# Three parts of queries and keys in memory instead of six combinations

**Profile.** The page is one execution under the profiler, slowest core; times in us unless marked ns, Lnnn a source line. Parts: engine busy times, 40 slices in busy tenths (PEclk is TensorE's granted clock), DMA queues, the critical chain, the costliest instruction groups (busy, mean ns, idle before and its releaser), DMA issues. The chain is left out here.

```text
span 1801.0 us, 36070 instructions
## 1 busy us (share of the span) xinstructions
PE 1412.6 (78%) x10454; PEld 786.2 (44%) x10454; DVE 1288.5 (72%) x6089; ACT 1029.3 (57%) x1509; POOL 1043.7 (58%) x1002
## 2 busy tenths in 40 slices
PE   6787755887453888888888888888888888259998
PEld 3454533675321444444444444444444444125555
DVE  2444434444776999999999999999999996325542
ACT  1232220343012899999999999999999997011111
POOL 0122221113133888998989989889989888234400
PEclk8898885999665899999999999999999999669999
DMA  5666675563225122222222222222222221221200
GB/s 165 184 211 212 189 217 109 132 133 96 96 93 157 32 55 54 54 54 55 53 54 54 54 54 54 54 54 55 58 56 55 55 55 67 103 93 61 102 8 16
DMA packets 240641, 158.15 MB, mean 88 GB/s; under 512 B 145591, under 2 KB 206653, under 8 KB 239933
## 3 DMA queue, kind: packets, MB, share of 16 engines
q1 hardware_dynamic: 240446, 155.95, 32.1%
HBM read 85.38 MB, written 70.53 MB: 87 GB/s over the span
## 5 line engine op out<-in xcount | busy, mean ns | idle before, releaser
L1070 DVE MAX8 cand<-S 128x8 f32<-128x101 f32 (+1 forms) x4096 | 761.9, 248 | 12.3 <-DVEq L1130 8.4
L1186 ACT ACTIVATE W<-psB 128x512 f32<-128x512 f32 (+1 forms) x832 | 467.9, 638 | 71.7 <-PE psB L1259 70.2
L1025 POOL TENSOR_SCALAR N<-S,next 128x1601 bf16<-128x1601 f32 x256 | 411.9, 1609 | 42.7 <-DVE next L1091 22.8
L1029 POOL TENSOR_SCALAR N<-N 128x1601 bf16<-128x1601 bf16 x256 | 390.9, 1527 | 49.2 <-POOL N L1025 39.6
L1168 ACT COPY S<-psS 128x1601 f32<-128x1601 f32 x256 | 389.8, 1523 | 42.0 <-PE psS L1234 30.7
L1256 PE MATMUL psB<-Q,K 99*128 99x512 bf16 (+1 forms) x832 | 320.2, 385 | 31.6 <-POOL N L1029 25.6
L1259 PE MATMUL psB<-negbig,N 128*128 128x128 bf16 (+1 forms) x3328 | 323.0, 219 | 0.0
L1234 PE MATMUL psS<-K,Q 96*128 96x512 bf16 (+1 forms) x1024 | 223.3, 341 | 114.0 <-ACT S L1168 96.6
L1259 PEld LDWEIGHTS psB<-negbig,N 128*128 128x128 bf16 (+1 forms) x3328 | 259.7, 99 | 99.5 <-issue 1.1
L1272 PE MATMUL psO<-W,VO 128*32 128x512 f32 x1536 | 205.4, 607 | 0.7 <-ACT W L1186 0.7
L368 POOL TENSOR_TENSOR Pt<-R,Pt 128x512 bf16<-128x512 f32 (+1 forms) x56 | 58.8, 1049 | 205.6 <-DVE Pt L362 205.6
(11 more groups left out here) (121 smaller groups left out, 1905.2 us busy)
## 6 DMA issues: line engine op xcount, KB each, us to landing
K<-kc_d SPq DMA_DIRECT2D x64, 300.2 KB, 3.0
oc_d<-OL SPq DMA_DIRECT2D x256, 64.0 KB
odd<-oc_d SPq DMA_DIRECT2D x24, 512.0 KB, 4.5
kc_d<-Pt SPq DMA_DIRECT2D x24, 384.0 KB, 3.8
vc_d<-vhc SPq DMA_DIRECT2D x4, 1664.0 KB, 7.0
VO<-vc_d SPq DMA_DIRECT2D x64, 104.0 KB, 3.5
cs<-in_ctx_dram SPq DMA_DIRECT2D x4, 1536.0 KB
kc_d<-Pt SPq DMA_DIRECT2D x24, 256.0 KB, 4.1
```

The source lines that it names most:

```text
L1025: nc.gpsimd.tensor_scalar(N[r][w][:, 0:LC], S[r][w][:, 0:LC], -1.0, next8[r][:, w, 7:8], ALU.mult, ALU.add).then_inc(s_half, 1)
L1029: nc.gpsimd.tensor_scalar(N[r][w][:, 0:LC], N[r][w][:, 0:LC], FAR, 0.0, ALU.min, ALU.max).then_inc(s_pick, 1)
L1070: run = nc.vector.max(cand[:, w, 8 * c:8 * c + 8], S[r][w][:, c * RUN:min(LC, (c + 1) * RUN)])
L1186: nc.scalar.activation(W[0:rows[kt], slot(k, kt), :], psB[bank(k, j)][0:rows[kt], :], ACT.Exp).then_inc(s_e, 1)
```

**Timings so far.**

| | us |
|---|---|
| median of 3 runs | 1801.54 (1795.81 to 1802.66) |
| the profiled execution's own time | 1802.79 |
| its span in the profile | 1801.0 |
| VectorE busy | 1288.5 (72%) |
| TensorE matmul busy | 1412.6 (78%) |
| DMA bytes moved | 158.15 MB, mean 88 GB/s |

**Task.**

```python
m = silu(mod) @ w_ada + b_ada              # nine shifts, scales and gates
h = _ln(x) * (1 + sc_msa) + sh_msa
h = _self_attn(h, w_qkv, b_qkv, w_so, b_so)        # softmax(q k / 4) v in windows
x = x + h * g_msa
h = _ln(x) * (1 + sc_mca) + sh_mca
h = _topk_cross_attn(h, context, w_q, b_q, w_kv, b_kv, w_co, b_co)   # top 16 of 1601 keys
x = x + h * g_mca
h = _ln(x) * (1 + sc_mlp) + sh_mlp
x = x + _swiglu(h, w_m1, b_m1, w_m2, b_m2) * g_mlp
```

**Modification.** Memory holds the three parts alone (`PARTS` in place of `COMBO`, part outermost). A store of a split tile writes each part once, in three transfers of one part each; before, three transfers of three, two and one parts wrote six. A load fills the six combinations with three transfers for the keys and three for the queries, of 48, 32 and 16 rows; before, one transfer of 96 rows each. With the values that makes seven transfers for a group or unit in place of three. The rows of a combination are now ordered by part and then by dimension.

```diff
-        qs_d = nc.dram_tensor("qs_d", [U * HD, COMBO, L], BF16)
-        ks_d = nc.dram_tensor("ks_d", [U * HD, COMBO, L], BF16)
+        qs_d = nc.dram_tensor("qs_d", [PARTS, HD, U, L], BF16)
+        ks_d = nc.dram_tensor("ks_d", [PARTS, HD, U, L], BF16)
-        qc_d = nc.dram_tensor("qc_d", [U * HD, COMBO, L], BF16)
-        kc_d = nc.dram_tensor("kc_d", [U * HD, COMBO, LC], BF16)
+        qc_d = nc.dram_tensor("qc_d", [PARTS, U * HD, L], BF16)
+        kc_d = nc.dram_tensor("kc_d", [PARTS, U * HD, LC], BF16)
...
-            for c, m in ((0, 3), (3, 2), (5, 1)):
-                a = 0 if up else PARTS - m
-                sp.dma_start(dram[bass.ds(b * C + chunk * P, P), c:c + m, c0:c0 + n],
-                             t["Pt"][j % 2][:, a:a + m, 0:n]).then_inc(t["parted"][j % 2], 16)
+            for a in range(PARTS):
+                sp.dma_start(rows_of(dram, a, b, chunk)[:, :, c0:c0 + n],
+                             t["Pt"][j % 2][:, a, 0:n]).then_inc(t["parted"][j % 2], 16)
+
+        def self_rows(dram, a, b, chunk):
+
+            return dram[a, :, bass.ds(b * HEADS + chunk * (P // HD), P // HD), :].rearrange("d u l -> u d l")
+
+        def context_rows(dram, a, b, chunk):
+
+            return dram[a, bass.ds(b * C + chunk * P, P), :].rearrange("(o r) l -> o r l", o=1)
+
+        def combinations(up):
+
+            return [(c, m, 0 if up else PARTS - m) for c, m in ((0, 3), (3, 2), (5, 1))]
...
-            LOADS = 3
+            LOADS = 7
...
-                    rows = bass.ds(g * (G * HD), G * HD)
-                    for dst, src in ((K[k], ks_d), (Q[k], qs_d)):
-                        sp.dma_start(dst[0:KROWS, :].rearrange("r (u l) -> r u l", l=L),
-                                     src[rows, :, :].rearrange("(u d) c l -> (d c) u l", d=HD)).then_inc(s_ld[k], 16)
+                    for dst, src, up in ((K[k], ks_d, False), (Q[k], qs_d, True)):
+                        for c, m, a in combinations(up):
+                            sp.dma_start(dst[c * HD:(c + m) * HD, :].rearrange("r (u l) -> r u l", l=L),
+                                         src[a:a + m, :, bass.ds(g * G, G), :].rearrange("a d u l -> (a d) u l")
+                                         ).then_inc(s_ld[k], 16)
...
-                        for dst, src in ((K[k], kc_d), (Q[k], qc_d)):
-                            sp.dma_start(dst[0:KROWS, :],
-                                         src[bass.ds(u * HD, HD), :, :].rearrange("d c l -> (d c) l")
-                                         ).then_inc(s_ld[k], 16)
+                        for dst, src, up in ((K[k], kc_d, False), (Q[k], qc_d, True)):
+                            for c, m, a in combinations(up):
+                                sp.dma_start(dst[c * HD:(c + m) * HD, :], src[a:a + m, bass.ds(u * HD, HD), :]
+                                             ).then_inc(s_ld[k], 16)
```

More of the change, by code:

```diff
@@ L368, in split_pool, with split_sync @@
             nc.gpsimd.tensor_tensor(Pt[:, last, 0:n], R[:, 0:n], Pt[:, 1, 0:n], ALU.subtract).then_inc(t["part3"], 1)
-        def split_sync(sp, t, b, J, j, n, dram, chunk, c0, up):
+        def split_sync(sp, t, b, J, j, n, dram, chunk, c0, rows_of):
             sp.wait_ge(t["part3"], at(J * b + j + 1))
             sp.sem_inc(s_held, 1)
-            for c, m in ((0, 3), (3, 2), (5, 1)):
-                a = 0 if up else PARTS - m
-                sp.dma_start(dram[bass.ds(b * C + chunk * P, P), c:c + m, c0:c0 + n],
-                             t["Pt"][j % 2][:, a:a + m, 0:n]).then_inc(t["parted"][j % 2], 16)
+            for a in range(PARTS):
[7 more added lines that the diff above has]
+            return [(c, m, 0 if up else PARTS - m) for c, m in ((0, 3), (3, 2), (5, 1))]
         def add_buffers(s):
@@ L476, in body @@
                     for j in range(JC):
-                        split_sync(sp, f, b, J, j, width[j], kc_d, j % KC, (j // KC) * GT * P, False)
+                        split_sync(sp, f, b, J, j, width[j], kc_d, j % KC, (j // KC) * GT * P, context_rows)
                     sp.wait_ge(s_vc, at(NV * b + NK))
@@ L482, in body @@
                     for j in range(JC, J):
-                        split_sync(sp, f, b, J, j, L, qs_d if isq[j] else ks_d, j % KC, 0, isq[j])
+                        split_sync(sp, f, b, J, j, L, qs_d if isq[j] else ks_d, j % KC, 0, self_rows)
                     sp.wait_ge(s_vc, at(NV * (b + 1)))
@@ L1340, in _ @@
                     for j in range(J):
-                        split_sync(sp, f, b, J, j, L, qc_d, j, 0, True)
+                        split_sync(sp, f, b, J, j, L, qc_d, j, 0, context_rows)
                 for b in range(B - 2, B):
                     for j in range(J):
-                        split_sync(sp, f, b, J, j, L, qc_d, j, 0, True)
+                        split_sync(sp, f, b, J, j, L, qc_d, j, 0, context_rows)
                 for k in range(2):
```

**After the run.** Faster: a run takes 0.64% less time than it did.

The kernel takes 1788.69 us (median of 4 runs, 1785.53 to 1789.83) beside 1800.8 us for the kernel before (median of 4, timed in the same session): a ratio of 0.9936, with a 95% interval of 0.9915 to 0.9956. That is faster by 12 us, half of what was forecast. The profiled execution took 1788.37 us, its span is 1786.6 us.

A forecast was written before the change was run, and what follows sets the result against it. The prediction took the projection stage's loop of split, store and landing to set its pace: 24 rounds times 1.1 us is 26 us, taken as 24, with nothing from self-attention or cross-attention, giving 1777 us, range 1752 to 1799.

The forecast's parts named there:

- a loop of split, store and landing sets the pace of the projection stage: Projection stage: no engine is full; VectorE's first cast waits for stores to land, 92.7 us in all.
- the bytes add 1.1 us to a landing: Projection stage: halving each store round's bytes saves about 1.1 us in each of 24 rounds, 26 us, taken as 24.
- with as many issues: Projection stage: each store round falls from 768 KB to 384 KB while the number of store issues stays the same.
- TensorE would take over as the limit: Projection stage: where TensorE becomes the limit some of the 26 us gain is lost, leaving 24 us.
- self-attention would not feel seven loads for three: Self-attention: four more issues of some 0.4 us put the last load 1.7 us later, inside the gap before the scores.
- nothing would come of the loads in cross-attention: Cross-attention: VectorE is busy for 723 of 750 us and loads are fetched units ahead, so no change in time.

**Why the gain came out at half.**

The kernel became 12.1 us faster (1800.8 to 1788.69 us, ratio 0.9936, 0.9915 to 0.9956) where 24 us were forecast. The main cause of the gain is the halved store traffic of the context's keys: with the layout changed for the cross-attention tensors alone, the kernel fell by 17.2 us (1795.85 to 1778.68 us in one session, ratio 0.9901), and its projection stage from 216.0 to 188.7 us. What took part of it back is the new row order of self-attention's queries and keys: with the layout changed for these alone, fewer bytes are stored and the kernel is 5.0 us slower (ratio 1.0026, 1.0014 to 1.0037). A late start of cross-attention, some 3 us, lies within the 17.2 us. Stage times here run from the first cast to the last store's issue, in one profiled execution of each kernel, and may be off by some us between sessions.

- That a loop of split, store and landing sets the pace of the projection stage, since VectorE may write a buffer only when its stores have landed: right. With four buffers in place of two, and nothing else changed, the stage of the kernel before fell from 216.0 to 164.7 us, and the cast's wait for stores from 92.7 to 19.8 us.
- That the bytes add 1.1 us to a landing (the time from a store's issue until its data are there), over 24 rounds of two tiles 26 us, of which 24 would be left: mis-sized in both of its parts. The 1.1 us came from the median and the best landing of all stores together (3.2 and 2.1 us). The context's stores alone landed in 3.8 to 4.1 us at the median, and in 1.9 with half the bytes, so their 16 rounds had some 2 us each to gain; they gave 27.3 us of stage, 1.7 a round. The 8 rounds of self-attention's tiles, which the sum had gaining 8.8 us, cost 5.0 us where they alone were changed, and some 6 us on top of the context's change (ratio 0.9936 against 0.9901; 8.8 us of stage).
- The step that failed is "with as many issues": it took a store with half the bytes, in the same number of transfers, for one that lands sooner wherever its rows lie. Part outermost, then dimension, then unit puts the 128 rows of a tile in memory as eight groups of sixteen, at two strides. One such store took 616 ns to issue at the median in place of 338, and moved with the DMA engines at a share of 0.48 in place of 0.94. In the tile followed, a buffer came back 4.62 us after the first issue in place of 3.41, with half the bytes. With the three parts side by side in evenly spaced rows, at the same bytes, the issue took 332 ns, the share went up to 1.00, the buffer came back after 2.78 us, and the stage took 187.5 us in place of 197.5: the kernel's ratio was 0.9885 in place of 0.9936.
- That TensorE would take over as the limit and cost some of the gain: not the reason here. TensorE was busy for 64.5 of 80 us after the change, at a granted clock of 0.85 in place of 0.86. It came near full (77.0 of 80) only with four buffers and half the bytes together.
- That self-attention would not feel seven loads for three: right, 155.1 us before and 155.5 after. The last load is issued 1.9 us later, where 1.7 was forecast (four issues of 0.4 us would be 1.6).
- That nothing would come of the loads in cross-attention: right for its steady part, where VectorE is busy for 721 of 750 us, and wrong for its first unit, which nothing is fetched ahead of. Its scores started 3.4 us after VectorE's memsets ended, in place of 0.1. Loading the values first left 2.8 us of that and did not change the time (ratio 0.9937). The DMA engines were at 0.37 in that stretch, in place of 0.94.

The terms of the two profiled executions: 18.5 us from the stage, less 3.3 at the start of cross-attention, less 1.5 by which the first cast was later in this execution, ahead of all that was changed, leave 13.7 of the 14.4 us between the profiled spans; the other 0.7 is spread over the rest.

Two things stay open. How the cost of the stores in two strides divides between their longer issue and their slower moving is not shown, since evenly spaced rows mended both at once. And that the cross-attention loads are slow because blocks of rows that do not join keep them on few engines is inferred from the engines' share, not shown by a run; issuing seven loads also took 4.71 us in place of 1.52 for three.

**What to carry to other kernels.**

When a layout in memory is changed to move fewer bytes, write down the address pattern of every transfer that touches it: the same count of transfers with fewer bytes can be slower if the rows of one tile no longer lie at one stride, and a trace shows it in the issue time of the transfer and in the DMA engines' share while the transfer runs. Where a wait for landings sets the pace, try the buffers before the bytes: four in place of two gave 43 us here (1795.85 to 1752.56), the layout 12. The two helped together (ratio 0.9688): with four buffers alone the DMA engines were at 1.00 of their time over 80 us of the stage, and halving the bytes brought them to 0.68.

**What the runs showed of the hardware.**

A store of 128 rows of 1 KB took 332 to 371 ns to issue at the median where the rows were evenly spaced, and 606 to 616 ns where they lay as eight groups of sixteen at two strides. While the latter moved, the DMA engines' share stayed at 0.48 (140 GB/s) over 5.5 us; evenly spaced stores of the same size brought it to 1.00 (344 GB/s) in the quarters of a microsecond that they filled. With four buffers in the kernel before, stores and loads together kept the DMA engines of the core at a share of 1.00 at 260 GB/s over 80 us, and the median landing of a store rose from 3.2 to 5.3 us.
